# Layer-norm statistics by pairs of input pieces, and layer-two weight casts placed behind the low parts

**Trace summary.** The page is one execution under the profiler, slowest core; times in us unless marked ns, Lnnn a source line. Parts: engine busy times, 40 slices in busy tenths (PEclk is TensorE's granted clock), DMA queues, the critical chain, the costliest instruction groups (busy, mean ns, idle before and its releaser), DMA issues.

```text
span 91.4 us, 1707 instructions; the slowest of 8 cores (90.2 to 91.4 us)
## 1 busy us (share of the span) xinstructions
PE 82.0 (90%) x630; PEld 54.9 (60%) x630; DVE 66.1 (72%) x134; ACT 69.4 (76%) x95; POOL 26.3 (29%) x39
## 2 busy tenths in 40 slices
PE   3998899989999999999999998989999998999430
PEld 3765477648888887768688763735454544554110
DVE  2279686899677699779999995486791797355640
ACT  6006779999986877669799599994999999997000
POOL 7043659990018985020006930000000000000000
PEclk9999999999999999999999999999999999999998
DMA  1979899300004407897205065002323006302020
GB/s 39 216 176 329 254 348 336 141 0 0 0 7 115 118 0 241 88 265 74 25 7 230 0 255 204 0 0 97 129 81 160 7 0 245 100 0 68 7 58 13
DMA packets 13357, 10.13 MB, mean 111 GB/s; under 512 B 8736, under 2 KB 10912, under 8 KB 13088
## 3 DMA queue, kind: packets, MB, share of 16 engines
q1 hardware_dynamic: 13344, 9.97, 37.5%
HBM read 4.73 MB, written 1.05 MB: 63 GB/s over the span
## 4 chain that ended last, share of the span: by engine, by line
PE 50%; ACT 20%; DVE 15%; issue 4%; DMA 4%; POOL 2%; ACTq 0%; DVEq 0%; POOLq 0%
PE bank L747 31%; ACT probs L627 14%; PE bank L814 7%; DMA rows<-in_x 4%; PE bank L792 3%; ACT probs L583 3%; POOL rstd L226 2%; DVE up_lo L354 2%; PE bank L761 2%; PE bank L699 2%; DVE stats L298 2%; DVE hf L347 2%; DVE hf L437 1%; PE bank L826 1%; ACT L547 1%
## 5 line engine op out<-in xcount | busy, mean ns | idle before, releaser
L627 ACT ACTIVATE probs<-bank,shift 128x1024 f32<-128x1024 f32 x32 | 32.6, 1130 | 2.0 <-PE bank L792 2.0
L814 PE MATMUL bank<-probs,v_all 128*32 128x256 f32 x256 | 16.9, 384 | 1.0 <-DVE y_sum L467 0.4
L747 PE MATMUL bank<-up_hi,w_hi 128*128 128x512 f32 x32 | 13.0, 406 | 0.3 <-DVE up_lo L354 0.3
L747 PE MATMUL bank<-mid_hi,w_hi 128*128 128x512 f32 x32 | 12.9, 403 | 0.0
L747 PE MATMUL bank<-up_lo,w_hi 128*128 128x512 f32 x32 | 12.5, 392 | 0.0
L747 PE MATMUL bank<-mid_lo,w_hi 128*128 128x512 f32 x32 | 12.5, 391 | 0.0
L814 PEld LDWEIGHTS bank<-probs,v_all 128*32 128x32 f32 x256 | 7.1, 109 | 6.4 <-issue 1.4
L238 POOL CAST up_hi<-hf 128x512 fp32r<-128x512 f32 x7 | 5.3, 779 | 12.7 <-ACT hf L607 12.7
L607 ACT ACTIVATE bank<-bank,small 128x512 f32<-128x512 f32 x9 | 5.9, 658 | 2.9 <-PE bank L747 2.9
L428 DVE STREAM_TRANSPOSE rows<-q_parts 128x512 f32<-128x512 f32 x7 | 7.9, 1129 | 0.0
L437 DVE STREAM_TRANSPOSE hf<-bank 128x512 f32<-128x512 f32 x8 | 5.7, 711 | 3.0 <-PE bank L814 3.0
(11 more groups left out here) (83 smaller groups left out, 136.0 us busy)
## 6 DMA issues: line engine op xcount, KB each, us to landing
raw<-in_weights SPq DMA_DIRECT2D x2, 1024.0 KB, 10.0
mid_hi<-rows SPq DMA_DIRECT2D x4, 512.0 KB, 3.2
xn_lo<-rows SPq DMA_DIRECT2D x2, 512.0 KB, 4.7
rows<-in_x SPq DMA_DIRECT2D x2, 256.0 KB, 3.4
raw<-in_weights SPq DMA_DIRECT2D x2, 256.0 KB, 8.4
y_sum<-in_xT SPq DMA_DIRECT2D x1, 512.0 KB, 9.3
kept_queries<-q_full SPq DMA_DIRECT2D x2, 256.0 KB, 2.7
xn_hi<-rows SPq DMA_DIRECT2D x1, 512.0 KB, 3.2
```

The costliest lines, as they stand in the source:

```text
L627: nc.scalar.activation(probs[:, n % E_RING, half].rearrange("p g m -> p (g m)"), score_slot(2 * n + half).rearrange("p g n -> p (g n)"), A ...
L747: last = nc.tensor.matmul(hidden_bank(n), w_hi[:, at + i * HID:at + i * HID + P], h[:, u, i], start=(i == 0 and part == 0), stop=(i == KB ...
L814: last = nc.tensor.matmul(out, v_all[:, s, HALVES * g + h, c * HD:c * HD + QUAD], probs[:, n % E_RING, g // 2, g % 2, c * POS:(c + 1) * PO ...
```

**Starting point.**

- Time, median of 3 (range): 93.44 us (92.91 to 93.57)
- Profiled execution: its time, span on the slowest core: 93.16 us, 91.4 us
- Granted TensorE clock, the eight cores: 0.981 to 0.998
- TensorE matmul busy: 82.0 us (90%)
- ScalarE busy: 69.4 us (76%)
- VectorE busy: 66.1 us (72%)
- GpSimd busy: 26.3 us (29%)
- Chain that ended last: TensorE, ScalarE, VectorE: 50%, 20%, 15% of the span

**Reference program.**

```python
xn = (x - mean(x)) / sqrt(var(x) + 1e-5)            # x: 32 x 256 x 128
q = xn @ wq.T + bq                                   # keys and values are q as well
q.reshape(16, 32, 256, 8)                            # heads by reshape alone
attn = softmax(q @ q.T / sqrt(128)) @ q;  attn @ wu.T + bu
h = silu((xn @ w1.T) * s1) * ((xn @ w2.T) * s2)      # 128 -> 512, ternary weights
h = gelu((h @ h1.T) * t1); h = gelu((h @ h2.T) * t2) # 512 -> 512, twice
out = x + attention + (h @ w3.T) * s3                # 512 -> 128
```

**Modification.** The statistics, variances and powers go by pairs of pieces (0, 1 and 2, 3), each with its own signal, in place of all four of a tile at once. In the first tile VectorE centres pieces 1 and 3 alone, which ScalarE scales, and centres and scales pieces 0 and 2 in one instruction each after their power. In the second tile VectorE normalises pieces 0 and 1 as before, with the first pair's power. GpSimd takes four powers of two columns in place of two of four columns. The casts of the layer-two weights wait until VectorE has written the low parts of blocks 2 to 7.

```diff
--- before.py
+++ after.py
@@ -31,6 +31,7 @@
 TILES = TOKENS // TT
 SUB = TT // P
 SUBS = TOKENS // P
+PAIRS = SUB // 2
 KB = HID // P
 
 
@@ -221,9 +222,10 @@
             pool.memset(v_all[:, :, :, ONES:VALUE_COLS].rearrange("p s n v -> p (s n) v"), 1.0).then_inc(sem["ones_set"], 1)
             pool.wait_ge(sem["const_set"], 1)
 
-            def power(u):
-                pool.wait_ge(sem["var_ready"], u + 1)
-                nc.gpsimd.tensor_tensor(mem["rstd"][:, u], mem["var_eps"][:, u], mem["minus_half"][:], ALU.pow).then_inc(sem["rstd_ready"], 1)
+            def power(u, pair):
+                two = slice(2 * pair, 2 * pair + 2)
+                pool.wait_ge(sem["var_ready"], PAIRS * u + pair + 1)
+                nc.gpsimd.tensor_tensor(mem["rstd"][:, u, two], mem["var_eps"][:, u, two], mem["minus_half"][:, two], ALU.pow).then_inc(sem["rstd_ready"], 1)
 
 
             def round_up(piece):
@@ -267,14 +269,17 @@
                 high, low = up_hi[:, k // KB, k % KB], up_lo[:, k // KB, k % KB]
                 nc.gpsimd.tensor_tensor(low, hf[:, k], high.bitcast(F32), ALU.subtract).then_inc(sem["gated_low_pool"], 1)
 
-            power(0)
+            power(0, 0)
+            power(0, 1)
             round_up(0)
-            power(1)
+            power(1, 0)
+            power(1, 1)
             round_up(1)
             round_up(2)
             round_weights(1)
             gated_low(0)
             gated_low(1)
+            pool.wait_ge(sem["gated_low_done"], UNITS - 2)
             round_weights(2)
             square_norms(0)
             q_low(0)
@@ -292,41 +297,33 @@
             dve.memset(mem["ones_row"][:], 1.0).then_inc(sem["ones_ready"], 1)
 
 
-            def statistics(u):
+            def variance(u, pair):
                 dve.wait_ge(sem[f"x_loaded{u}"], 16)
-                for s in range(SUB):
+                for s in range(2 * pair, 2 * pair + 2):
                     nc.vector.bn_stats(out=mem["stats"][:, u, s], in_=x_nat[:, u, s]).then_inc(sem["stats_done"], 1)
-
-            def variance(u):
-                dve.wait_ge(sem["stats_done"], SUB * (u + 1))
-                for s in range(SUB):
+                dve.wait_ge(sem["stats_done"], SUB * u + 2 * pair + 2)
+                for s in range(2 * pair, 2 * pair + 2):
                     nc.vector.bn_aggr(out=mem["moments"][:, u, s], in_=mem["stats"][:, u, s]).then_inc(sem["moments_done"], 1)
-                dve.wait_ge(sem["moments_done"], SUB * (u + 1))
-                nc.vector.tensor_scalar(mem["var_eps"][:, u], mem["moments"][:, u, :, 1], EPS, None, ALU.add).then_inc(sem["var_ready"], 1)
+                dve.wait_ge(sem["moments_done"], SUB * u + 2 * pair + 2)
+                nc.vector.tensor_scalar(mem["var_eps"][:, u, 2 * pair:2 * pair + 2], mem["moments"][:, u, 2 * pair:2 * pair + 2, 1], EPS, None, ALU.add
+                                        ).then_inc(sem["var_ready"], 1)
 
 
             def negate_means(u):
-                dve.wait_ge(sem["rstd_ready"], u)
+                dve.wait_ge(sem["rstd_ready"], PAIRS * u)
                 nc.vector.tensor_scalar(minus_mean, mem["moments"][:, u, :, 0], -1.0, None, ALU.mult).then_inc(sem["negated"], 1)
 
 
-            def normalise_half(u):
-                dve.wait_ge(sem["rstd_ready"], u + 1)
-                for s in range(SUB // 2):
+            def normalise(u, pieces):
+                for s in pieces:
+                    dve.wait_ge(sem["rstd_ready"], PAIRS * u + s // 2 + 1)
                     nc.vector.tensor_scalar(xn_nat[:, u, s], x_nat[:, u, s], mem["moments"][:, u, s, 0:1], mem["rstd"][:, u, s:s + 1],
                                             ALU.subtract, ALU.mult).then_inc(sem["normed"], 1)
 
 
-            def centre(u):
-                for s in range(SUB):
+            def centre(u, pieces):
+                for s in pieces:
                     nc.vector.tensor_scalar(xn_nat[:, u, s], x_nat[:, u, s], mem["moments"][:, u, s, 0:1], None, ALU.subtract).then_inc(sem["centred"], 1)
-
-
-            def scale_half(u):
-                dve.wait_ge(sem["rstd_ready"], u + 1)
-                for s in range(0, SUB, 2):
-                    dve.wait_ge(sem["centred"], s + 1)
-                    nc.vector.tensor_scalar(xn_nat[:, u, s], xn_nat[:, u, s], mem["rstd"][:, u, s:s + 1], None, ALU.mult).then_inc(sem["normed"], 1)
 
 
             def xn_low(u):
@@ -467,15 +464,15 @@
                 nc.vector.scalar_tensor_tensor(out=to, in0=down_bank(), scalar=scales[:, 4 * KB:4 * KB + 1], in1=to, op0=ALU.mult, op1=ALU.add
                                                ).then_inc(sem["ff_added"], 1)
 
-            statistics(0)
-            variance(0)
-            centre(0)
-            scale_half(0)
-            statistics(1)
-            variance(1)
+            variance(0, 0)
+            variance(0, 1)
+            centre(0, (1, 3))
+            normalise(0, (0, 2))
+            variance(1, 0)
+            variance(1, 1)
             negate_means(1)
             xn_low(0)
-            normalise_half(1)
+            normalise(1, (0, 1))
             for k in range(UNITS):
                 gate(k)
                 if k == 0:
@@ -548,9 +545,9 @@
 
 
             def scale_other_half(u):
-                act.wait_ge(sem["rstd_ready"], u + 1)
                 for s in range(1, SUB, 2):
-                    act.wait_ge(sem["centred"], s + 1)
+                    act.wait_ge(sem["rstd_ready"], PAIRS * u + s // 2 + 1)
+                    act.wait_ge(sem["centred"], s // 2 + 1)
                     nc.scalar.activation(xn_nat[:, u, s], xn_nat[:, u, s], ACT.Copy, scale=mem["rstd"][:, u, s:s + 1]).then_inc(sem["normed_act"], 1)
 
 
@@ -561,7 +558,7 @@
 
 
             def scale_last_half(u):
-                act.wait_ge(sem["rstd_ready"], u + 1)
+                act.wait_ge(sem["rstd_ready"], PAIRS * (u + 1))
                 for s in range(SUB // 2, SUB):
                     act.wait_ge(sem["centred_act"], s - SUB // 2 + 1)
                     nc.scalar.activation(xn_nat[:, u, s], xn_nat[:, u, s], ACT.Copy, scale=mem["rstd"][:, u, s:s + 1]).then_inc(sem["normed_act"], 1)
```

**Forecast.** Two chains in a row bind: a VectorE, GpSimd, scaling, TensorE relay to 11 us, then low parts near 18 us; from 20 us TensorE's hidden products. 93.44 - 0.55 (casts) - 0.3 (pairs) = 92.6 us, range 91.9 to 93.5.

**After the run.** Run time went down by 1.1%.

The changed kernel takes 92.38 us (median of four runs, 91.82 to 92.68) against 93.5 us of the four runs beside it: a ratio of 0.9887, 95% interval 0.9857 to 0.9917, that is 1.1% faster. The profiled execution took 92.27 us; its slowest core spans 90.5 us in place of 91.4, and the median core 90.0 in place of 91.0.

The account below looks back on a forecast made before the run.

Parts of the forecast that it names:

- two separate terms: Whole kernel: casts moved behind the low parts, 0.55 us won; pairs in the relay up to 11 us, about 0.3 us.
- would take 1.24 us without casts beside them: Near 18 us, first hidden block: second low part on VectorE ends near 17.83 + 1.24 = 19.1 us instead of 20.0.
- TensorE could follow only 0.55 us of it: First hidden block: TensorE's matmuls, 0.23 us apart, reach that point near 19.5 instead of 20.05 us, about 0.55 us won.
- nothing would be given back later: After the moved casts: they end near 26 us, before the query squares need GpSimd and far ahead of layer two.
- the pairs would be worth 0.3 us: Relay up to 11 us: about 0.3 us taken as mean, since no row has a power of two columns.
- two prices for a power of two columns: GpSimd's power: 0.55 us, pairs win about 0.5 us together; or 1.1 us, second tile's last pieces about 0.5 us later.
- the second tile's last power would end 0.5 us earlier and all pieces with it: Second tile: first pair's power starts some 0.6 us earlier; at 0.55 us a power, all pieces arrive about 0.5 us earlier.
- the separate scaling and two centrings leaving VectorE would help: VectorE's front: separate scaling of two pieces and two centrings drop out, counted within the pairs' about 0.5 us together.

**Why the prediction was right, and which term was too small.**

It forecast 92.6 us from 93.44, a fall of 0.85 us in two separate terms; 92.38 against 93.5 us was measured, a fall of 1.1 us. The main cause of the outcome is two independent gains of about half a microsecond each. The layer-two casts moved behind the low parts and nothing else made the kernel 0.58% faster (92.76 against 93.34 us); the pairs with the casts left where they were made it 0.52% faster (92.82 us). The fall of 1.1%, with an interval from 0.8 to 1.4%, lies on the border between the two outcomes that the prediction held likeliest, within 1% (0.50) and faster by over 1% (0.43), and settles for neither.

- That the low parts of gated blocks 2 and 3, for which TensorE's first products of layer one wait, would take 1.24 us without casts beside them: 1.28 us, in place of 1.70 to 2.17. Right.
- That TensorE could follow only 0.55 us of it, because its own hidden products need the time to get there: the stretch from the first hidden product to the first query product fell from 6.09 to 5.59 us. Right. With the casts held back behind these two low parts alone, the later ones slowed to 2.93 from 2.50 us for four, and the kernel still took 92.36 us: only these two stood in the way.
- That nothing would be given back later: the casts were done at 25.5 us, GpSimd idled 1.40 us before the query squares, and layer one's main stretch began 0.95 us earlier and kept its length of 7.28 us. From the first query product to the end the cores took 67.04 us before and 67.10 after. Right.
- That the pairs would be worth 0.3 us: this term was mis-sized. The first hidden product came 0.61 us earlier (14.04 to 13.43 us behind the first statistics), and about 0.5 us of it was measured at the end with the pairs alone. The 0.3 was called the mean of two prices for a power of two columns, 0.55 us (a gain of 0.5) and 1.1 us (a loss of 0.5). The plain mean of these is nothing; 0.3 gives the first price four times the weight of the second, and no row said so. The power takes 0.69 us, near the first price, and the loss did not come. That the gain came out as large as with the price of 0.55 us is in part luck, as the next point shows.
- That the second tile's last power would end 0.5 us earlier and all pieces with it: it ended 0.31 us earlier (5.87 to 5.56 us behind the first statistics, median of the cores). More was won than that because VectorE's two pieces there wait only for the first pair's power: they began 0.49 us earlier (5.91 to 5.42, median of the cores), on six of the eight cores while the last power was still running. They were done 0.76 us earlier (6.86 to 6.10), because before they and GpSimd's next casts had started within 0.1 us of each other and the second piece took 0.63 us beside a cast; now the two take 0.34 and 0.42 us on six cores. This is read from the traces; whether the split of the statistics or that of the powers pays, and in which tile, was not tried apart. The limit moved to VectorE's own queue, which on those six is busy without a gap from the second tile's first statistics up to the low part of the first tile, and from there to TensorE. On the two others the gain was smaller (first hidden product at 13.98 and 13.73 us): TensorE was still at the matmuls on zeros that stand ahead of the transposes in its queue when the first piece was normalised (6.12 and 6.09 us), and its first transpose started only at 7.60 and 7.23 us.
- That the separate scaling and two centrings leaving VectorE would help: it did not. With that list alone, on whole-tile statistics and powers, the first hidden product came 0.13 us later behind the first statistics than before (14.17 us), since the centrings had been free inside the wait for the power.

The stall in the middle is two engines slowing each other: side by side, four casts took 3.21 us in place of 2.29 and two low parts up to 2.17 in place of 1.28. The Trainium skill, SBUF — State Buffer, section "Who interferes with whom", states that a VectorE instruction with two SBUF inputs contends with a GpSimd instruction that reads SBUF, and one with at most one SBUF input, outside what it calls the 2-port perf modes, does not. The runs agree on both: the low parts read two SBUF tensors and are slowed, while the gate products, which read one of theirs from PSUM, took 1.40 us for two both under the casts and without them. The second tile's normalising reads one SBUF tensor, beside a column of means and one of powers, and its second piece took 0.63 us beside a cast on all eight cores before, against 0.34 us for a piece that started ahead of the cast in the changed kernel; whether it ran in such a mode no run here shows.

**What to carry to other kernels.**

Two engines that slow each other cost time only where one of them is being waited for: move the other's work behind just those instructions, and check that its own consumer is far enough away. In a relay between engines, split the statistics so that each receiver waits for its own part alone; even when the last part is hardly earlier, the receivers that no longer wait for it are. Instructions that lie inside another wait are free, and taking them out by making a later one longer costs time (0.13 us at the front here, too little to show in the kernel's time).

**What the runs showed of the hardware.**

The power on GpSimd took 1.01 us for four columns and 0.69 us for two in the second tile. A straight line through these two would be about 0.16 us a column and 0.37 us beside, an estimate. Halving the columns thus saved a third of the time, not half; two such powers back to back took 1.38 us on one core of the kernel with the pairs alone.

The length of the mutual slowdown is not steady: before the change the same two low parts took 1.70 us on one core and 2.17 on another in one execution. The trace shows what differed: on all eight cores, of a low part and a cast that overlapped, the one that started second took longer. On the first of these cores low part 2 started 0.05 us ahead of a cast and took 0.68 us, the cast 1.10. On the other it started 0.01 us behind a cast and took 1.15 us, the cast 0.62. No run moved one against the other on purpose.
